# Layer-norm statistics by an accumulating sum and a Square pass on ScalarE, and the next block's transposes placed inside the first down tile

**Profiler page.** How to read it: one execution, slowest core, us unless ns; L and a number is a source line. 1 busy time by engine, 2 the same in 40 slices (tenths; PEclk the granted TensorE clock), 3 DMA queues, 4 the chain that set the end, 5 groups by cost and what they waited for, 6 DMA issues and landing times.

```text
span 133.5 us, 2424 instructions
## 1 busy us (share of the span) xinstructions
PE 124.0 (93%) x773; PEld 106.9 (80%) x773; DVE 100.0 (75%) x335; ACT 64.4 (48%) x122; POOL 68.0 (51%) x127
## 2 busy tenths in 40 slices
PE   5989998699999979999998999999999999999960
PEld 5958877599988869998886999998889587996820
DVE  3088899968888988688879876896984748987541
ACT  4079985521079999401989422019890050411320
POOL 6158555166877656588677666785640101011030
PEclk9999999999999999999999999999999999999855
DMA  2789969991000000000000000000000000304062
GB/s 55 207 233 313 228 110 302 331 289 37 5 2 2 0 0 0 5 2 0 0 0 0 0 5 0 0 0 5 2 0 0 0 0 0 130 32 157 0 221 93
DMA packets 9710, 9.24 MB, mean 69 GB/s; under 512 B 1675, under 2 KB 9443, under 8 KB 9699
## 3 DMA queue, kind: packets, MB, share of 16 engines
q1 hardware_dynamic: 9426, 9.06, 23.3%
q10 hardware_dynamic: 272, 0.03, 0.2%
HBM read 7.00 MB, written 2.10 MB: 68 GB/s over the span
## 4 chain that ended last, share of the span: by engine, by line
PE 35%; POOL 30%; DVE 25%; issue 7%; POOLq 0%; ACT 0%; DVEq 0%
PE dn L873 12%; POOL gs_n L328 11%; POOL gs_f L332 8%; POOL gs_ne L329 6%; PE up L836 5%; DVE gs L539 4%; PE up L769 4%; DVE gs_row L524 4%; POOL rstd L337 3%; DVE bn L570 3%; PE up L932 3%; DVE xr L615 3%; DVE h_lo L561 2%; PE tp L836 2%; DVE wo_lo L510 2%
## 5 line engine op out<-in xcount | busy, mean ns | idle before, releaser
L328 POOL TENSOR_TENSOR gs_n<-gs_row,half_pos 64x1 f32<-64x1 f32 x32 | 23.7, 741 | 24.6 <-DVE gs_row L524 24.4
L873 PE MATMUL dn<-wo_hi,h_lo 128*128 128x256 f32 x128 | 32.7, 289 | 1.3 <-DVE h_lo L561 1.3
L873 PE MATMUL dn<-wo_lo,h_hi 128*128 128x256 f32 x128 | 33.3, 292 | 0.1
L873 PE MATMUL dn<-wo_hi,h_hi 128*128 128x256 f32 x128 | 32.3, 283 | 0.0
L873 PEld LDWEIGHTS dn<-wo_hi,h_lo 128*128 128x128 f32 x128 | 22.6, 190 | 2.2 <-DVE h_lo L561 1.5
L873 PEld LDWEIGHTS dn<-wo_lo,h_hi 128*128 128x128 f32 x128 | 22.7, 190 | 1.4 <-issue 1.3
L393 ACT ACTIVATE h_hi<-up,biT 128x512 fp32r<-128x512 f32 x20 | 13.8, 689 | 20.5 <-PE up L836 18.8
L337 POOL TENSOR_TENSOR rstd<-ve,half_neg 128x1 f32<-128x1 f32 x16 | 10.8, 674 | 24.6 <-DVE ve L578 23.9
L873 PEld LDWEIGHTS dn<-wo_hi,h_hi 128*128 128x128 f32 x128 | 22.7, 190 | 0.3 <-issue 0.2
L332 POOL TENSOR_TENSOR gs_f<-gs_ne,neg_two 64x1 f32<-64x1 f32 x31 | 17.8, 575 | 2.6
L539 DVE SCALAR_TENSOR_TENSOR gs<-gs_t,gs_f,gs 64x32 f32<-64x32 f32 x31 | 7.8, 252 | 12.8 <-POOL gs_f L332 12.8
(11 more groups left out here) (152 smaller groups left out, 234.7 us busy)
## 6 DMA issues: line engine op xcount, KB each, us to landing
xr<-in_x SPq DMA_DIRECT2D x4, 512.0 KB, 7.9
wo_raw<-in_L_cond_Wo SPq DMA_DIRECT2D x2, 1024.0 KB, 6.5
out<-xr SPq DMA_DIRECT2D x8, 256.0 KB, 2.2
wi_raw<-in_L_cond_Wi SPq DMA_DIRECT2D x4, 256.0 KB, 3.6
wi_raw<-in_L_cond_Wi SPq DMA_DIRECT2D x1, 1024.0 KB, 6.6
gb<-in_L_cond_gamma SPq DMA_DIRECT2D x2, 128.0 KB, 4.9
gb<-in_L_cond_beta SPq DMA_DIRECT2D x2, 128.0 KB, 5.9
w_sb<-in_L_cond_gate_w SPq DMA_DIRECT2D x1, 64.0 KB, 6.3
```

What stands on the lines that cost most here:

```text
L328: finish(g.tensor_tensor(gs_n[:, i:i + 1], d, half_pos[0:2 * R, :], ALU.pow))
L873: last = nc.tensor.matmul(dn[d % 2][:, 0:H], h[:, k, cut], w[:, b, k, :], start=False, stop=(n == len(order) - 1))
```

**Timings so far.**

| what | value |
|---|---|
| time, median of 3 | 135.17 us (135.07 to 135.34) |
| the profiled execution | 135.3 us, its span 133.5 us |
| granted TensorE clock, mean | 0.971 |
| TensorE (PE) busy | 124.0 us, 93% |
| VectorE (DVE) busy | 100.0 us, 75% |
| GpSimd (POOL) busy | 68.0 us, 51% |
| ScalarE (ACT) busy | 64.4 us, 48% |

**Reference program.**

```python
# layer 0, per batch row b with expert e = itok[b]; H = 256, I = 1024
h = gelu(x @ Wi[e] + bi[e])            # exact gelu
r = h @ Wo[e] + bo[e] + x
mu  = mean(r, -1)
var = mean(square(r - mu), -1)
y = (r - mu) * rsqrt(var + 1e-12) * gamma[e] + beta[e]

# layer 1, hidden = y, R = 32
U_o, V_o = gram_schmidt(U), gram_schmidt(V)      # 32 columns, one after the other
basis = U_o @ V_o.T
pooled = mean(hidden, 1)
base = sigmoid(relu(pooled @ gate_w1.T + gate_b1) @ gate_w2.T + gate_b2)
strength = base * sigmoid(score)
out = hidden + strength * ((hidden @ basis @ basis.T[:, :R]) @ resp_w.T + resp_b + safety_bias)
```

**Patch.** For tiles 0 to 11 the residual sum becomes one VectorE instruction that also accumulates the row sum; ScalarE turns it into the negative mean and makes a Square pass whose accumulator is the sum of squared deviations. The batch-norm instructions are left for tiles 12 to 15. The gamma step and GpSimd's power of each block's last tile move into the next block's up phase, behind unit 0. TensorE's transposes of the next block stand inside the first down tile, after 7 of its matmuls in block 0 and after 14 in blocks 1 and 2.

```diff
@@ gpsimd
                 for it in range(NI):
                     gs_next(blk, "up", it)
+                    if blk >= 1 and it == 0:
+                        inv_std(blk * TB - 1)
                 gs_next(blk, "turn", 0)
                 for t in range(TB):
-                    if t == TB - 1:
-                        inv_std(blk * TB + t)
                     gs_next(blk, "down", t)
-                    if t < TB - 1:
+                    if t < TB - 1 or blk == NB - 1:
                         inv_std(blk * TB + t)
@@ scalar
+            def squares(d):
+                act.wait_ge(r_done, d + 1)
+                nc.scalar.activation(neg_mu[:, d:d + 1], r_sum[:, d:d + 1], ACT.Copy,
+                                     scale=-1.0 / H).then_inc(mu_done, 1)
+                act.wait_ge(mu_done, d + 1)
+                nc.scalar.activation(sq[:], xr[:, d, :], ACT.Square, bias=neg_mu[:, d:d + 1],
+                                     accum_out=sq_sum[:, d:d + 1]).then_inc(sq_done, 1)
...
             for blk in range(NB):
+                if blk >= 1:
+                    squares(blk * TB - 1)
                 for it in range(NI):
                     gelu(blk * NI + it)
...
+                    squares(0)                    # block 0, after w1T
                     act.wait_ge(setup_pe, 3)
                     nc.scalar.activation(UT[:], misc[0:R, 0:H], ACT.Copy)
                     nc.scalar.activation(rwT[:], misc[0:R, H:2 * H], ACT.Copy).then_inc(setup_act, 1)
+                    squares(1)
+                    squares(2)
+                if 1 <= blk < NB - 1:
+                    squares(blk * TB)
...
                     th_evac(blk - 1)
+                if blk == 1:
+                    squares(blk * TB + 1)
+                    squares(blk * TB + 2)
                 if blk == 2:
                     act.wait_ge(gate_dve, 1)
                     gate_relu(0)
+                    squares(blk * TB + 1)
                     gate_tanh(0)
+                    squares(blk * TB + 2)
@@ vector
             def ln_sum(d):
                 dve.wait_ge(down_done, d + 1)
-                v.tensor_tensor(xr[:, d, :], dn[d % 2][:, 0:H], xr[:, d, :], ALU.add).then_inc(r_done, 1)
+                if d < ACT_STATS:                 # ACT_STATS = 12
+                    v.scalar_tensor_tensor(out=xr[:, d, :], in0=dn[d % 2][:, 0:H], scalar=ones[:],
+                                           in1=xr[:, d, :], op0=ALU.mult, op1=ALU.add,
+                                           accum_out=r_sum[:, d:d + 1]).then_inc(r_done, 1)
+                else:
+                    v.tensor_tensor(xr[:, d, :], dn[d % 2][:, 0:H], xr[:, d, :], ALU.add).then_inc(r_done, 1)
...
             def ln_guard(d):                      # ln_gamma waits alike
+                if d < ACT_STATS:
+                    dve.wait_ge(sq_done, d + 1)
+                    v.tensor_scalar(ve[:, d:d + 1], sq_sum[:, d:d + 1], 1.0 / H, LN_EPS,
+                                    ALU.mult, ALU.add).then_inc(stat_done, 1)
...
+                    if blk >= 1 and it == 0:
+                        ln_guard(blk * TB - 1)
+                        ln_gamma(blk * TB - 1)
...
                     ln_sum(d)
-                    gs_eliminate(step)
-                    ln_partial(d)
-                    gs_spread(step + 1)
-                    ln_moments(d)
-                    gs_outer(step + 1)
-                    if blk < 3 and t >= 1:
-                        ln_beta(d - 1)
-                    ln_guard(d)
-                    ln_gamma(d)
                     if blk == 3:
+                        ln_partial(d)
+                        ln_moments(d)
+                        ln_guard(d)
+                        ln_gamma(d)
                         ln_beta(d)
-                    if blk < BPS and t >= 1:
-                        w1_rest(blk * WC + t - 1)
+                    else:
+                        gs_eliminate(step)
+                        gs_spread(step + 1)
+                        gs_outer(step + 1)
+                        if t >= 1:
+                            ln_beta(d - 1)
+                            if blk < BPS:
+                                w1_rest(blk * WC + t - 1)
+                        if t < TB - 1:
+                            ln_guard(d)
+                            ln_gamma(d)
@@ tensor
                     last = nc.tensor.matmul(dn[d % 2][:, 0:H], h[:, k, cut], w[:, b, k, :],
                                             start=False, stop=(n == len(order) - 1))
+                    if blk + 1 < NB and (t, n) == (0, NI - 2 if blk == 0 else 2 * NI - 3):
+                        for k in range(KH):
+                            x_transposes(blk + 1, k)
...
                 for it in range(NI):
                     up_unit(blk * NI + it)
-                if blk + 1 < NB:
-                    for k in range(KH):
-                        x_transposes(blk + 1, k)
                 for t in range(TB):
```

More of the change, by code:

```diff
@@ L78, in cond_seq_kernel @@
         ve = sb("ve", [P, NT])
+        r_sum = sb("r_sum", [P, NT])
+        neg_mu = sb("neg_mu", [P, NT])
+        sq_sum = sb("sq_sum", [P, NT])
+        sq = sb("sq", [P, H])
         rstd = sb("rstd", [P, NT])
@@ L177, in cond_seq_kernel @@
         r_done = sem("r_done")
+        mu_done = sem("mu_done")
+        sq_done = sem("sq_done")
         bo_done = sem("bo_done")
@@ L216, in cond_seq_kernel @@
         WARM = 9
+        ACT_STATS = (NB - 1) * TB
         GS_UNITS = ((0, 2, 4, 7), (1, 3, 5, 7), (1, 3, 5, 7), (0, 2, 4, 6))
@@ L572, in ln_moments @@
             def ln_moments(d):
-                dve.wait_ge(bn_done, d + 1)
+                dve.wait_ge(bn_done, d - ACT_STATS + 1)
                 v.bn_aggr(mv[:, d, :], bn6[:, d, :]).then_inc(mv_done, 1)
             def ln_guard(d):
-                dve.wait_ge(mv_done, d + 1)
-                v.tensor_scalar(ve[:, d:d + 1], mv[:, d, 1:2], LN_EPS, None, ALU.add).then_inc(stat_done, 1)
+                if d < ACT_STATS:
[3 more added lines that the diff above has]
+                else:
+                    dve.wait_ge(mv_done, d - ACT_STATS + 1)
+                    v.tensor_scalar(ve[:, d:d + 1], mv[:, d, 1:2], LN_EPS, None, ALU.add)\
+                     .then_inc(stat_done, 1)
             def ln_gamma(d):
@@ L583, in ln_gamma @@
                     dve.wait_ge(rows_in[d // TPS], 32)
-                dve.wait_ge(mv_done, d + 1)
-                v.scalar_tensor_tensor(out=xr[:, d, :], in0=xr[:, d, :], scalar=mv[:, d, 0:1],
-                                       in1=gb[:, d // TPS, 0, :], op0=ALU.subtract, op1=ALU.mult)\
+                if d < ACT_STATS:
+                    dve.wait_ge(sq_done, d + 1)
+                    mu, center = neg_mu[:, d:d + 1], ALU.add
+                else:
+                    dve.wait_ge(mv_done, d - ACT_STATS + 1)
+                    mu, center = mv[:, d, 0:1], ALU.subtract
+                v.scalar_tensor_tensor(out=xr[:, d, :], in0=xr[:, d, :], scalar=mu,
+                                       in1=gb[:, d // TPS, 0, :], op0=center, op1=ALU.mult)\
                  .then_inc(y_done, 1)
```

**After the run.** Change in run time: -1.3%.

The changed kernel takes 133.44 us (median of 6 runs, 132.0 to 133.94), the kernel before in the same series 135.25 us (6 runs, 135.07 to 136.03). The ratio is 0.9873, 95% interval 0.9827 to 0.9918: 0.8 to 1.7% faster. The profiled execution took 132.0 us with a span of 130.2 us.

The account below looks back on a forecast made before the run. TensorE was taken to bound the kernel up to the last block's down tiles, busy 124.0 of 133.5 us. Removing two waits gave 135.17 - 1.5 = 133.7 us, range 133.0 to 135.1.

Parts of the forecast that it names:

- Only what TensorE waits for can be won, and those two waits go: Turns of blocks 1 and 2: TensorE's waits ahead of the x transposes should go, 1.5 us in two pieces.
- The waits sum to 1.5 us: TensorE ahead of the x transposes: 0.8 us at block 1's turn, 0.68 us at block 2's, 1.5 us together.
- Fourteen matmuls put ahead of the transposes cover the wait, so the move takes it away: Turns of blocks 1 and 2: two sevens of ready down matmuls, 1.0 us or a little less each, outlast the wait.
- VectorE's relief only makes the gain safer, and comes from the 7.1 us of batch-norm work: VectorE, off TensorE's path: loses twelve batch-norm pairs, 7.1 us, may give about 1 us back; loosens Gram-Schmidt chain and h_lo backlog.
- ScalarE gains about 10 us and can bear it: ScalarE's queue, 48% busy: gains twelve pairs with accumulator reads, estimated 0.8 us per tile or 10 us in all.
- The rival, a ring of VectorE waiting for Squares and ScalarE for sums: Sums and h_lo delayed about 1 us per block beyond slack; three blocks return 3 us, about 136.7 us; slower 0.11.
- Block 0's 1.3 us stays: Block 0's first down tile: TensorE's 1.3 us wait stays, since VectorE's work before that h_lo is untouched.
- The tail just moves earlier: Last block: its tiles keep their form, so the tail should just move earlier.

Follow-up runs that it names:

- the order alone: Only VectorE's and GpSimd's lists reordered against the kernel before: Gram-Schmidt step unsplit, last tile's guard, gamma, power in next up phase, w1_rest ahead; 133.66 us beside 134.51.

**Why the prediction came true in its time, and where a step of it failed.**

The forecast was 133.7 us, faster; measured were 133.44 us against 135.25 us. That it came so close is in part luck: the prediction gave the gain to the moved transposes, which alone do not win it, and the change held a second remedy for the same two waits. The main cause of the gain: two stops of TensorE ahead of the x transposes at the turns of blocks 1 and 2, 1.01 and 0.89 us by its weight loads, disappear because VectorE no longer comes late with the low part h_lo of the GELU output. VectorE comes earlier because of the new order of the lists: with the order alone, the batch-norm instructions still on VectorE and the transposes in their old place, TensorE's stretch from block 0's second down tile to block 3 fell from 62.02 to 60.17 us (a dip of the clock taken out, an estimate), against 60.10 us for the whole change; from the third down tile on, behind the dip, it is 56.65 us with the order alone, 56.66 with the whole change and 58.57 before.

- *Only what TensorE waits for can be won, and those two waits go.* Right. The stretch got 1.92 us shorter, 1.88 us of it at the two turns (4.87 to 3.86 and 4.73 to 3.86 us).
- *The waits sum to 1.5 us.* Too small by 0.4 us. The sum took the waits from the matmul rows (0.8 and 0.68 us), whose ends are modelled; the weight-load rows of the same stops show 1.01 and 0.89 us idle, and that is what came back. The Trainium skill (Perfetto Trace Analysis, section Identifying the Most-Contended Engine) judges TensorE's headroom by MFU and the busy share of LDWEIGHTS, and not by matmul busy time. It speaks of shares of a window; on the two single stops here this trace agrees, 1.90 us idle by the weight loads against 1.49 by the matmuls, and 1.92 us came back.
- *Fourteen matmuls put ahead of the transposes cover the wait, so the move takes it away.* This is the step that failed. With the move alone the stretch fell by 0.56 us. At block 2's turn the 14 matmuls did cover the wait, and TensorE then stood for the h_lo of units 6 and 7 at the end of the same tile: 4.73 us for the turn, as before. Covering a wait for an engine that runs late wins only as much as the next thing wanted from that engine allows. With all of the change but the move, the stretch was 60.11 us, and the kernel took 133.49 us beside 134.51.
- *VectorE's relief only makes the gain safer, and comes from the 7.1 us of batch-norm work.* This failed too. The relief was the gain, and the order gives it with the work left on VectorE. With the statistics on ScalarE but the last tile's steps in their old places, the two turns got 1.19 us shorter, a new wait for ScalarE gave 0.9 us back, and the stretch fell by 0.25 us. With only GpSimd's power put behind the next Gram-Schmidt factor it fell by 1.56 us, with only the Gram-Schmidt step no longer split by batch-norm instructions by 1.52 us. VectorE's busy time fell by 2.9 us (100.0 to 97.1), not by some 6: the accumulating sum costs 475 + 79 ns against 413 ns, 1.7 us for twelve tiles. The rest was not taken apart; a batch-norm record overlaps its neighbours (one of 0.41 us that starts at 39.01 us ends behind the next one's start at 39.35).
- *ScalarE gains about 10 us and can bear it.* 12 x (201 + 510 + 187) ns = 10.8 us of records, its busy time 64.4 to 72.7 us. In the whole change TensorE waited for none of it.
- *The rival, a ring of VectorE waiting for Squares and ScalarE for sums.* It did not bite in the changed kernel, but it is real: with the statistics on ScalarE and the last tile's guard, gamma and power in their old places, TensorE waited 0.9 us for a ScalarE evacuation that stood behind a Square pair, and that pair 4.07 us for VectorE's sum. With these steps in the next up phase, and the split of the next weights ahead of guard and gamma, that wait is gone.
- *Block 0's 1.3 us stays.* Right in effect: it became 0.9 and 0.6 us in two places of the same tile, and the next tile started at 26.12 instead of 26.27 us; 0.13 us of that were there before block 0's down tiles began.
- *The tail just moves earlier.* Right: 35.01 and 35.00 us from block 3 to the last tile's first sum. The profile's further 1.23 us behind it come from the granted clock, 0.50 at the end of the one execution and 1.00 in the other.

**What to carry to other kernels.**

Before covering a wait by moving other work ahead of it, ask why the releasing engine is late and what is wanted from it next: a covered wait came back at the next operand here (0.56 us won of 1.92), while putting the links of a two-engine chain (one VectorE step, one GpSimd factor) ahead of work that nobody waits for won 1.85 us with no instruction removed. Test the parts of a change one by one even when it was forecast well: with the new order in place, the move of the transposes added 0.01 us and the statistics on ScalarE at most 0.1, and two halves of the order that each took nearly all did not add. Read the size of a TensorE stop from its weight loads.

**What the runs showed of the hardware that was not expected.**

GpSimd's small operations took longer in some places than in others. The power of a 64x1 column took 0.54 us in one place and 0.98 in another, the 128x1 power 0.55 and 1.29 us. The longer ones fell in stretches where VectorE ran steps with two SBUF inputs: at 39.69 us its gamma and beta steps, 0.47 us each, at 40.48 us a 128x512 subtraction of 0.67 us. The Trainium skill (SBUF — State Buffer, section SBUF: two separate sides) describes the port pair that VectorE and GpSimd share as an exclusive lock, taken against a GpSimd instruction that reads SBUF by a VectorE instruction with two SBUF inputs, which the loser waits out whole. The surpluses of 0.44 and 0.74 us, about one such VectorE instruction each, agree with it, but no run here took the VectorE instruction away.

The granted clock fell to half for some microseconds in one execution and not in another of the same kernel. Of the 44 executions of the kernel before that ran beside the experiments, the 16 with a mean clock of 0.99 or more took 133.75 to 134.38 us, and the others 134.06 to 136.77 us; the changed kernel took 132.0 and 132.1 us at 0.995, and 133.09 to 133.94 us at 0.963 to 0.983. A fall stood at the end of the program (from 125 us on in the profile of before) or in the midst of down tiles (25 to 29 us in that of the order alone). Ahead of the latter TensorE had been busy 3.58 of 5 us, with one stop of 1.30 us, a stop that the kernel before has too, without a fall. What decides between the two was not found out.
